# A graph network on 64 graphs: the attention mask moves from a TensorE product to a VectorE operation in PSUM, and both ends of the program are rearranged

**Profile.** One profiled execution on the slowest core, in us unless ns is written; L12 is line 12 of the kernel. 1 busy time (PEld: TensorE's weight loads), 2 busy tenths in 40 slices (PEclk: granted clock), 3 DMA queues, 4 the chain that ended last, 5 costly groups with the idle time before them and its releaser, 6 DMA issues.

```text
span 148.9 us, 3707 instructions
## 1 busy us (share of the span) xinstructions
PE 138.2 (93%) x1049; PEld 123.7 (83%) x1062; DVE 114.9 (77%) x515; ACT 107.4 (72%) x292; POOL 108.1 (73%) x199
## 2 busy tenths in 40 slices
PE   6799989999999999999999999999999999999830
PEld 2288977889898989899898989899998988988720
DVE  0999977898978899779697988587957687786630
ACT  0567436575788897949878769967884968898960
POOL 8342498998999893999989798749698859523330
PEclk9999999999999999999999999999999999999985
DMA  3797504033052432404525250202202320221143
GB/s 87 215 299 192 147 0 118 23 105 111 4 143 70 126 90 90 121 27 120 143 70 141 75 141 2 75 2 78 63 0 57 91 70 0 74 73 46 39 111 97
DMA packets 26136, 13.17 MB, mean 88 GB/s; under 512 B 889, under 2 KB 26114, under 8 KB 26114
## 3 DMA queue, kind: packets, MB, share of 16 engines
q1 hardware_dynamic: 25830, 12.78, 30.4%
q10 hardware_dynamic: 284, 0.13, 0.3%
HBM read 8.72 MB, written 4.19 MB: 87 GB/s over the span
## 4 chain that ended last, share of the span: by engine, by line
PE 82%; DVE 6%; ACT 3%; issue 2%; POOL 2%; DMA 2%; ACTq 0%; DVEq 0%
PE b_e L1116 10%; PE b_hg L1105 10%; PE b_pv L1125 9%; PE b_hg L1072 9%; PE b_agg L1087 9%; PE b_v L1096 8%; PE b_hg L1077 8%; PE b_turn L1018 8%; PE b_v L1018 5%; PE b_hg L1074 2%; DMA pool_of_tiles<-in_x 2%; POOL pool_of_tiles L386 1%; DVE bn L732 1%; PE b_hg L1061 1%; ACT att L491 1%
## 5 line engine op out<-in xcount | busy, mean ns | idle before, releaser
L732 DVE BATCH_NORM_STATS2 bn<-pool_of_tiles 128x6 f32<-128x128 f32 x128 | 27.6, 278 | 3.7 <-DMA pool_of_tiles<-in_x 3.4
L395 POOL TENSOR_SCALAR pool_of_tiles<-pool_of_tiles,neg_means,roots 128x128 f32<-128x128 f32 x60 | 27.4, 468 | 0.5
L402 POOL TENSOR_TENSOR pool_of_tiles<-att,pool_of_tiles 128x512 f32<-128x512 f32 x15 | 19.2, 1281 | 8.4 <-ACT att L491 8.3
L386 POOL TENSOR_SCALAR pool_of_tiles<-pool_of_tiles,neg_means,roots 128x128 f32<-128x128 f32 x52 | 24.3, 479 | 0.5
L365 POOL TENSOR_TENSOR roots<-variances,minus_half 128x8 f32<-128x8 f32 x13 | 21.3, 1641 | 0.0
L527 ACT ACTIVATE p<-logits,neg_max 128x128 f32<-128x128 f32 x64 | 20.4, 391 | 1.2 <-DVE neg_max L818 1.2
L491 ACT ACTIVATE att<-b_pv,rinv 128x128 f32<-128x128 f32 x64 | 18.2, 374 | 1.7 <-DVE rinv L825 1.4
L537 ACT ACTIVATE th<-b_hg 128x512 f32<-128x512 f32 (+1 forms) x17 | 9.7, 572 | 12.5 <-PE b_hg L1077 12.0
L1125 PEld LDWEIGHTS b_pv<-hW,pT 128*128 128x128 f32 x128 | 15.8, 191 | 3.2 <-issue 1.7
L1125 PE MATMUL b_pv<-hW,pT 128*128 128x129 f32 x128 | 17.2, 277 | 1.1 <-ACT pT L520 0.9
L1087 PEld LDWEIGHTS b_agg<-vals,onehot 128*128 128x128 f32 x128 | 15.8, 192 | 2.3 <-issue 2.3
(11 more groups left out here) (139 smaller groups left out, 270.0 us busy)
## 6 DMA issues: line engine op xcount, KB each, us to landing
adj<-in_adj SPq DMA_DIRECT2D x16, 256.0 KB, 3.0
pool_of_tiles<-in_x SPq DMA_DIRECT2D x15, 256.0 KB, 2.9
out<-pool_of_tiles SPq DMA_DIRECT2D x15, 256.0 KB, 2.4
out<-pool_of_tiles SPq DMA_DIRECT2D x2, 128.0 KB, 3.3
pool_of_tiles<-in_x ACTq DMA_DIRECT2D x1, 128.0 KB, 2.7
pool_of_tiles<-in_x SPq DMA_DIRECT2D x1, 128.0 KB, 2.5
W_loop<-in_L_gnn_W_loop SPq DMA_DIRECT2D x1, 64.0 KB, 2.1
Wg_loop<-in_L_gnn_Wg_loop SPq DMA_DIRECT2D x1, 64.0 KB, 2.2
```

The source lines that it names most:

```text
L386: ins = pool.tensor_scalar(graph(xn0[r], b), graph(x[g % X_RING], b), neg_means[m][:, 0, b:b + 1], rstd[0][m][:, b:b + 1], ALU.add, ALU.mult)
L395: ins = pool.tensor_scalar(graph(xn1[r], b), graph(x1[g % Y_RING], b), neg_means[r][:, 1, b:b + 1], rstd[1][r][:, b:b + 1], ALU.add, ALU.mult)
L732: ins = nc.vector.bn_stats(bn[k][r][:, b, :], graph(tile, b))
```

**Timings so far.**

| what | before |
|---|---|
| median of three runs | 150.64 us |
| the profiled execution, its span | 150.72 us, 148.9 us |
| TensorE busy | 138.2 us (93%) |
| VectorE busy | 114.9 us (77%) |
| ScalarE busy | 107.4 us (72%) |
| GpSimd busy | 108.1 us (73%) |
| chain that ended last | TensorE 82%, VectorE 6%, ScalarE 3% |

**Task.**

```python
h = relu(layernorm(x))                       # x: [64, 128, 128], 64 graphs of 128 nodes
# layer 0: for every relation r: onehot(adj == r) @ ((hW + b_r) * sigmoid((hW) Wg + bg_r))
# (adj holds only 0 and 1 here, so that one relation, "loop", is left; the others run only behind a flag)
x = x + relu(layer0(h, adj))
f = relu(layernorm(x))
# layer 1, attention over the graph:
h = f @ W_w.T + W_b;  q = h @ Q_w.T + Q_b;  k = h @ K_w.T + K_b
e = q @ k.T / sqrt(128)
e = where(e >= 0, e, 0.2 * e)
e = where(adj == 0, -1e9, e)
x = x + relu(softmax(e, axis=2) @ h)
```

**Modification.** In groups 0 to 14 TensorE no longer multiplies the mask in; `masked` becomes a float32 tile that holds 2^100 off the edges and 0 on them, and VectorE subtracts it from the scores in their PSUM bank (`take_mask`) ahead of the steeper branch. Group 15 keeps the product. The bias of h is added into `h_biased` in SBUF as before. The first norms of groups 1 and 2 move from VectorE to GpSimd. At the start the first group's statistics and roots come by halves, and part of the work on the gate's bias rows moves behind the first norm; its bias product is accumulated last instead of first. `gates_apart` is split into `h_product` and `gate_arguments`. At the end VectorE takes the last group's copies of the transposed exponentials and its scaling from ScalarE. The order of steps changes on every engine; of that only some stretches are shown.

```diff
-        def first_deviation(pool, S, g):
+        def first_deviation(pool, S, g, half=None):
 
             r = (g + AHEAD) % 2
-            pool.wait_ge(S["stats0"], g + 1)
+            first = g == 0 and half == 0
+            two = slice(graphs_of(half)[0], graphs_of(half)[-1] + 1)
+            var_done = S["var_eps0_first" if first else "var_eps0"]
+            pool.wait_ge(S["stats0_first" if first else "stats0"], g + 1)
             wait(pool, S["xn0"], g - 1)
-            pool.tensor_scalar(var_eps[0][r], mv[0][r][:, :, 1], EPS, 1.0, ALU.add, ALU.mult).then_inc(S["var_eps0"], 1)
-            pool.wait_ge(S["var_eps0"], g + 1)
-            pool.tensor_tensor(rstd[0][r], var_eps[0][r], minus_half[:, 0:PER], ALU.pow).then_inc(S["rstd0"], 1)
+            pool.tensor_scalar(var_eps[0][r][:, two], mv[0][r][:, two, 1], EPS, 1.0, ALU.add, ALU.mult).then_inc(var_done, 1)
+            if g >= FIRST_HERE:
+                pool.tensor_scalar(neg_means[r][:, 0, :], mv[0][r][:, :, 0], -1.0, 0.0, ALU.mult, ALU.add)
+            pool.wait_ge(var_done, g + 1)
+            pool.tensor_tensor(rstd[0][r][:, two], var_eps[0][r][:, two], minus_half[:, 0:len(graphs_of(half))], ALU.pow)\
+                .then_inc(S["rstd0_first" if first else "rstd0"], 1)
 
...
@@ -380,8 +394,8 @@
             m = (g + AHEAD) % 2
             wait_for_first_root(pool, S, g)
             wait(pool, S["h0_turned"], g - 1)
-            if g == AHEAD:
-                pool.wait_ge(S["xn0"], AHEAD)
+            if g == FIRST_HERE:
+                pool.wait_ge(S["xn0"], g)
             for b in range(PER):
                 ins = pool.tensor_scalar(graph(xn0[r], b), graph(x[g % X_RING], b), neg_means[m][:, 0, b:b + 1],
...
         def pool_program(pool, S):
-            first_deviation(pool, S, 0)
+            first_deviation(pool, S, 0, half=0)
+            first_deviation(pool, S, 0, half=1)
             first_deviation(pool, S, 1)
+            first_norm_here(pool, S, 1)
             first_deviation(pool, S, 2)
+            first_norm_here(pool, S, 2)
             both_deviations(pool, S, 0)
             second_norm(pool, S, 0)
             first_norm_here(pool, S, 3)
             both_deviations(pool, S, 1)
...
         def mask(act, S, g):
 
             act.wait_ge(S["adj_in"][g % ADJ_RING], 16 * (g // ADJ_RING + 1))
-            wait(act, S["scores"], g - 1)
-            nc.scalar.activation(masked[g % 2][:, :], adj[g % ADJ_RING][:, :], ACT.Square, bias=minus_one[:, 0:1],
+            if g < LAST:
+                wait(act, S["e_masked"], g - 1)
+            tile = masked_last if g == LAST else masked[g % 2]
+            nc.scalar.activation(tile[:, :], adj[g % ADJ_RING][:, :], ACT.Square, bias=minus_root[:, 0:1], scale=MASK_ROOT,
                                  accum_out=squares[:, 1, g:g + 1]).then_inc(S["masked"], 1)
 
...
-        def statistics(dve, S, g, k, tile):
+
...
+        def statistics(dve, S, g, k, tile, half=None):
...
+        def first_statistics(dve, S, g, half=None):
+            if half is None:
                 dve.wait_ge(S["x_in"][g % X_RING], 16 * (g // X_RING + (1 if g % X_RING else 0)))
+            else:
+                dve.wait_ge(S["x_half"][half], 16)
             wait(dve, S["xn0"], g - 1)
-            statistics(dve, S, g, 0, x[g % X_RING])
+            statistics(dve, S, g, 0, x[g % X_RING], half)
...
+        def take_mask(dve, S, g):
+
+            dve.wait_ge(S["masked"], g + 1)
+            dve.wait_ge(S["scores"], g + 1)
+            nc.vector.tensor_tensor(b_e[:, :], b_e[:, :], masked[g % 2][:, :], ALU.subtract).then_inc(S["e_masked"], 1)
+
+        def steep_branch(dve, S, g):
+            dve.wait_ge(S["hwS"], g + 1)
+            dve.wait_ge(S["e_masked"], g + 1)
+            wait(dve, S["logits"], PER * g)
+            nc.vector.scalar_tensor_tensor(by_graph(steep), by_graph(b_e), SLOPE - 1.0,
+                                           hW[g % 2][:, :, STEEP:STEEP + 1].to_broadcast([128, PER, D]), ALU.mult, ALU.max)\
+                .then_inc(S["steep"], 1)
+
+        def least_of_rows(dve, S, g, e, half=None):
+            r = g % 2
+            wait(dve, S["p"], g - 1)
...
         def scores_to_logits(dve, S, g, half=None):
 
             r = g % 2
             two = slice(graphs_of(half)[0], graphs_of(half)[-1] + 1)
             e = b_agg if half == 1 else b_e
+            if g < LAST:
+                least_of_rows(dve, S, g, b_e)
...
                                            ALU.mult, ALU.max).then_inc(S["steep"], 1)
-            wait(dve, S["p"], g - 1)
-            dve.wait_ge(S["steep"], counted_to(g, half))
-            for b in graphs_of(half):
-                nc.vector.tensor_tensor_reduce(graph(logits[r], b), graph(e, b), graph(steep, b), -1.0, 3.0e38,
-                                               ALU.add, ALU.min, neg_max[r][:, b:b + 1]).then_inc(S["logits"], 1)
+            least_of_rows(dve, S, g, e, half)
...
+        def attention_last(dve, S, half):
+            r = LAST % 2
+            two = slice(graphs_of(half)[0], graphs_of(half)[-1] + 1)
+            dve.wait_ge(S["rinv"], counted_to(LAST, half))
+            dve.wait_ge(S["att"], LAST)
+            wait(dve, S["y"], LAST - 1)
+            nc.vector.scalar_tensor_tensor(by_graph(att[r])[:, two, :], pv_view[:, two, 0:D], 0.0,
+                                           rinv[r][:, two].unsqueeze(2).to_broadcast([128, len(graphs_of(half)), D]),
+                                           ALU.max, ALU.mult).then_inc(S["att"], 1)
+
+        def pT_last(dve, S, half):
+            dve.wait_ge(S["p_turned"], counted_to(LAST, half))
+            dve.wait_ge(S["pT"], LAST)
+            wait(dve, S["pv"], LAST - 1)
+            c = columns_of(half)
+            source = b_agg if half == 1 else b_turn
+            nc.vector.tensor_copy(pT[LAST % 2][:, c], source[:, c]).then_inc(S["pT"], 1)
...
             dve.wait_ge(folded, 2)
             nc.vector.tensor_tensor(rest[0:96, :], rows[0:96, :], parts[0:96, :], ALU.subtract).then_inc(folded, 1)
+
+        def fold_gate_rest(dve):
             dve.wait_ge(folded, 3)
             nc.vector.tensor_copy(parts[32:64, :], rest[32:64, :])
...
         def vector_program(dve, S):
-            first_statistics(dve, S, 0)
+            first_statistics(dve, S, 0, half=0)
+            first_statistics(dve, S, 0, half=1)
             fold_gate_rows(dve)
             first_norm(dve, S, 0, half=0)
+            first_statistics(dve, S, 1)
             first_norm(dve, S, 0, half=1)
-            first_statistics(dve, S, 1)
+            fold_gate_rest(dve)
+            fold_turned(dve)
             first_statistics(dve, S, 2)
-            fold_turned(dve)
-            first_norm(dve, S, 1)
             gated_values(dve, S, 0, half=0)
             gated_values(dve, S, 0, half=1)
             first_statistics(dve, S, 3)
             residual(dve, S, 0)
-            first_norm(dve, S, 2)
...
-            first_statistics(dve, S, 5)
+            residual(dve, S, 2)
             second_statistics(dve, S, 2)
+            first_statistics(dve, S, 6)
             bias_h(dve, S, 3)
             gated_values(dve, S, 3)
+            take_mask(dve, S, 0)
+            steep_branch(dve, S, 0)
...
+            bias_h(dve, S, 12)
             second_statistics(dve, S, 11)
-            bias_h(dve, S, 12)
+            first_statistics(dve, S, 15)
+            take_mask(dve, S, 9)
             gated_values(dve, S, 12)
+            steep_branch(dve, S, 9)
+            hw_to_sbuf(dve, S, 10)
             scores_to_logits(dve, S, 9)
-            invert_sums(dve, S, 8)
...
             scores_to_logits(dve, S, 15, half=0)
             scores_to_logits(dve, S, 15, half=1)
             invert_sums(dve, S, 14)
+            pT_last(dve, S, 0)
+            pT_last(dve, S, 1)
             invert_sums(dve, S, 15, half=0)
+            attention_last(dve, S, 0)
             invert_sums(dve, S, 15, half=1)
+            attention_last(dve, S, 1)
             add_last_attention(dve, S, 0)
...
@@ -1056,21 +1151,30 @@
             wait(pe, S["vals"], vals)
             wait(pe, S["hwS"], hwS)
             for b in graphs_of(half):
-                if b % 2 == 0:
-                    nc.tensor.matmul(hg_view[:, b:b + 2, :], spread[:, :], twice(parts[:, :]), start=True, stop=False)
-                ins = nc.tensor.matmul(hg_view[:, b, :], graph(h0T[g % 2], b), w_hg[:, :], start=False, stop=b % 2 == 1)
-            ins.then_inc(S["hg_first" if first else "hg"], 1)
-
-        def gates_apart(pe, S, g, vals=0, hwS=0, h_biased=0, tanh=0):
+                nc.tensor.matmul(hg_view[:, b, :], graph(h0T[g % 2], b), w_hg[:, :], start=b % 2 == 0, stop=False)
+            pe.wait_ge(folded, 5)
+            b = graphs_of(half)[0]
+            nc.tensor.matmul(hg_view[:, b:b + 2, :], spread[:, :], twice(parts[:, :]), start=False, stop=True)\
+                .then_inc(S["hg_first" if first else "hg"], 1)
+
```

(220 more changed lines are left out.)

397 lines of the change are left out of this document (214 added, 183 removed), and 2 rows, old and new, of the table NAMES.

**After the run.** New time over old: 0.9771, so faster.

| what | before | after |
|---|---|---|
| median of ten runs | 150.63 us | 147.42 us (146.16 to 150.46) |
| ratio of after to before, 95% interval | | 0.9771 [0.9744, 0.9798] |
| the profiled execution, its span | 150.72 us, 148.9 us | 146.39 us, 144.6 us |

The kernel became faster by 2.3%. Four of the twelve executions of the changed kernel that were recorded took 149.2 to 150.5 us; the ratio leaves them out, and the median has them.

A forecast was written before the change was run, and what follows sets the result against it. The prediction took TensorE to bound the kernel between its ends. From 150.6 us it took 3.3 for the mask's product, added 1.7 for new waits, and took 0.8 (start) and 0.6 (end): 147.6 us, range 145.2 to 150.6.

The forecast's parts named there:

- What leaves TensorE: Between the ends: the mask's product leaves TensorE in 15 of 16 groups, 0.22 us each, saving 3.3 us.
- What the middle gives back: In the middle: VectorE, at 19.0 of 19.3 us, has hardly any slack; TensorE's new waits for it cost 1.7 us.
- The rival, VectorE in the way: First 40 us of the middle: VectorE becomes the bound, adding 3.3 us; 151.7 us in all; chance of slower 0.16.
- The start: At the start: bias-row work goes behind the first norm and the root comes by halves, saving 0.8 us.
- The end: At the end: the transposed weights' copy no longer queues behind ScalarE's attention, last scaling one instruction per half; saves 0.6 us.

**Why the total was right, and where the steps were wrong.**

The main cause of the gain is the mask's product that left a full TensorE, in an order of steps that gives VectorE room for the subtraction. Two kernels that have the new order and six filling products at the start (products that only keep TensorE busy) and differ in the mask alone differ by 0.21 us in each group and by 2.98 us at the last scores. Two others with the new order and without the added filling products, which differ besides only in steps behind the last scores, differ by 2.97 us there. Neither half is enough. The new order and ends without the mask's move (and with the filling products) took 149.97 us, 0.4% under the kernel before; the mask's move in the old order took 152.28 us, 1.0% over it.

- **What leaves TensorE, forecast as 15 x 0.22 = 3.3 us: right.** It measured 0.21 us for each group and 2.98 us at the last scores, 14 times 0.21. One of the 15 is hidden: where the product is gone, TensorE has a wait of about 0.2 us near 128 us that it lacks with the product. The Trainium skill, "TensorE: Matmul & The Clock Gate", section "Wait — 56ns, not 53.3ns?", has 215.7 ns from start to start for products of 512 columns at the full clock; the trace agrees, with 0.21 us for each group.
- **What the middle gives back, forecast as 1.7 us, since VectorE would stand at 19.0 of 19.3 us: wrong.** In the new order it gave back nothing that the traces show: TensorE is busy for 20.00 of 20 us with VectorE at 18.1 to 18.3. Only the wait of 0.2 us near 128 us, ahead of a transposition in the last group, lies behind a subtraction. The step took VectorE's old busy time, added the new work and read a price from the sum. The new order had changed the old time itself: without the mask, VectorE needs 15.60 us from 30 to 50 us where the old order needed 17.35. From 70 to 90 us, though, it needs 16.83 against 16.93, and nothing was given back there either. So the busy time alone did not decide it.
- **The rival, VectorE in the way: right for the old order.** With the mask moved and nothing else, the kernel was 1.6 us slower. Not VectorE's sum of work did it, at 19.1 of 20 us from 30 to 50 us, where TensorE was still full. One late subtraction at 59.5 us held the mask's tile, so ScalarE waited 2.35 us and TensorE 1.24 us behind it: this is the largest single loss, 1.5 us within one group. About 1.0 us of it was won back by group 14, and 1.0 us was lost again up to the last scores in shorter waits, which were not followed one by one.
- **The start, forecast as 0.8 us: right in kind, but little of it stayed.** The first transposition starts at 6.53 us instead of 7.46, which is 0.93 us, but TensorE then waits 0.26 us for the DMA of a weight, and the first group's relation starts only 0.23 us sooner (12.61 against 12.84 us). At 22 us TensorE waits 1.17 us for GpSimd's norm of group 3. The part that the forecast left out is the two first norms that moved to GpSimd: with them back on VectorE the kernel is 1.6 us slower, and group 3's first transposition starts 1.57 us later. All in all the last scores of the changed kernel start 3.23 us sooner than before (135.61 against 138.84 us); the mask has 2.98 us of that, so some 0.25 us is left for the start and the new order. The 0.6 us (0.3 to 0.9 us by its interval) by which the kernel with the mask on TensorE and the filling products beat the one before is no better measure, since the filling products come with a start that is 0.65 us sooner.
- **The end, forecast as 0.6 us: wrong.** From the last scores to the issue of the last stores it takes 5.85 us with the end on VectorE and on ScalarE, and 5.79 us in the kernel before. The last weighting no longer waits for its copy, but 0.75 us for ScalarE's scaling of group 14, which the forecast didn't follow.

So two errors cancelled, and that was luck: a give-back of 1.7 us of which 0.2 us came, against gains of 1.4 us at the ends of which some 0.2 us stayed. 147.6 us was forecast and 147.42 us measured; the sum was better than its terms.

**What to carry to other kernels.**

When the bounding engine is full, a product moved off it is worth its price in the chain, if the engine that takes the work gets its slot at a moment when nobody waits behind it: look for the buffer that the new step holds and for who needs it next, rather than at the busy share. Test a move both with and without the reordering that comes with it; here each alone gave under 1% or made it worse. A chain at an end has several waits close together, and taking one away uncovers the next, so follow the second one before counting a gain.

**What was not expected of the hardware.**

The granted clock can fall at the start though TensorE never pauses long. In the run with the mask back on TensorE it fell to half from about 8.7 to 12.1 us, after waits of 0.56 and 0.42 us; the first group's relation then came 1.69 us later. The kernel with the end back on ScalarE, whose start is that of the changed kernel, shows the same fall in an execution of 149.23 us, after waits of 0.50 and 0.56 us. The length of one wait doesn't decide it: in the trace of the changed kernel TensorE waits 1.00 and 0.26 us at the same two places, and the clock stays full. With four more filling products ahead of the first transposition, the two executions that were traced have the full clock and no wait of TensorE between 5 and 10 us. Three of the four executions of the changed kernel over 149 us have a mean granted clock of 0.981 or 0.982, and no shorter one has less than 0.984, which fits such a fall. The fourth and longest, 150.46 us, has 0.994; the fall takes 1.7 us of full clock, which would leave 0.989 at most, so its cause is another and stays open.

The last stores land at two speeds. From the issue of the last two stores to the end of the span it is 4.27 us in the kernel before and 3.14 us in the changed one, but this isn't the mask's doing. With the mask on TensorE it is 3.17 us in one kernel, and 4.18 us in another that adds the filling products; with the mask on VectorE it is 3.17 us with the filling products and 4.19 us with the two norms back on VectorE. About 1.1 of the 4.3 us between the two profiled spans is of this kind, and the profiled execution of the changed kernel, 146.39 us, lies 1.0 us under the median.
